# Early-fusion layer on one core: gating lora_B as the stationary operand, with permuted up projections

## The diff under test

lora_B is loaded with each of its LoRAs cut into eight groups of 128 output columns, one partition for a LoRA and a group. Four neighbouring columns by 32 ranks of this tile are the stationary operand of a product whose moving operand is the gate matrix `g8`, so that the ranks come out on partitions, in four blocks of 32, and no transposes or GpSimd copies are left. The output columns are then in another order, and `up` reads `up_w` through a view that puts them back; the bias is loaded in that order too. The gating and the whole fold are in tile 17. VectorE adds the rows of the first two layer-2 tiles ahead of a later tile's transposition, and it subtracts tile 3's low part within the first block's factors.

```diff
-    up_d = nc.dram_tensor("up_d", [2, NB * R8, NQR, D], F32, kind="Internal").ap()
+    up_d = nc.dram_tensor("up_d", [2, NB, RANK, D], F32, kind="Internal").ap()
...
+        bl_nat = place("bl_nat", [P, P, RANK], F32, S0 + 16 * KB)
+        bq_hi = place("bq_hi", [P, NB * R8, FOURS], F32R, S0)
+        bq_lo = place("bq_lo", [P, NB * R8, FOURS], F32R, X0 + 2 * KB)
...
+        UPS = FOURS // R8          # 4; FOURS = P // 4
...
-                    sp.dma_start(bias_r[96:97, :], bias.rearrange("(o n) -> o n", o=1)).then_inc(bias_in, 16)
+                    sp.dma_start(bias_r[96:97, :].rearrange("o (j e g) -> o j e g", j=4, e=R8),
+                                 bias.rearrange("(o e g j) -> o j e g", o=1, e=R8, j=4),
+                                 allow_slow_non_contiguous=True).then_inc(bias_in, 16)
...
+            own_b = lora_B.rearrange("n (e d) r -> (n e) d r", e=R8)
+                    pool.dma_start(bl_nat[:, 0:P - R8, :], own_b[:, 0:P - R8, :]).then_inc(lb_in, 16)
...
-            for c in range(OPB):
-                G.tensor_copy(bl_c[c][:, :, :], bl_nat[:, :, c, :]).then_inc(blc_ok, 1)
...
                 if g == T1 - 3:
-                    for c in range(1, OPB):
-                        b_out(c)
+                    for n in range(UPS):
+                        up_hi(n)
...
                 if g == T1 - 3:
                     lo_tile1(g + 1)
+                    up_lo(0)
+                    up_lo(1)
+                    up_lo(2)
                     dve.wait_ge(w2_in, 64)
-                    for j in range(5):
+                    split_fold(0)
+                    up_lo(3)
+                    for j in range(1, KC):
                         split_fold(j)
...
+                if T1 < g < T1 + 3:
+                    add_rows2(g - 1)
                 if g < T1 + 2:
                     newton(g + 3)
                 if T1 < g and g + 2 < TILES:
                     transposed(g + 2)
...
-                if g > T1:
+                if g > T1 + 2:
                     add_rows2(g - 1)
...
-                mm(side[n % 2][0:NB * R8, :], g8[:, :, :].rearrange("p b r -> p (b r)"),
-                   b_tr[:, :, k, half * P // 2:(half + 1) * P // 2, :].rearrange("p z o c -> p o z c"), start=True, stop=True).then_inc(bg_ps, 1)
+                for i in range(R8):
+                    four = 4 * (R8 * n + i)
+                    ins = mm(side[n % 2][:, :].rearrange("p (x g) -> p x g", g=R8)[:, :, i],
+                             bl_nat[:, four:four + 4, :].rearrange("p c r -> p (c r)"),
+                             g8[:, :, :].rearrange("p b r -> p (b r)"), start=True, stop=True)
+                ins.then_inc(bg_ps, 1)
...
                     elif g == T1 - 3:
-                        b_transposes(k)
                         if k == 0:
                             tile_transposes(g + 1)
-                        if k >= 3:
-                            fold(k - 3)
+                        if k < UPS:
+                            b_gating(k)
+                        for j in {2: (0,), 3: (1,), 4: (2,), 5: (3,), 6: (4, 5), 7: (6, 7)}.get(k, ()):
+                            fold(j)
                     elif g == T1 - 2:
-                        if k < 3:
-                            fold(5 + k)
                         if k == 4:
                             pe.wait_ge(fd_ev, 2 * KC)
                             tile_transposes(g + 1)
-                        if k % 2:
-                            b_gating(k - 1)
-                            b_gating(k)
...
-                    bt = batch_of(n)
+                    moved = up_w[0:KX, batch_of(n), :].rearrange("k (j e g) -> k e g j", j=4, e=R8)
...
-                        ins = mm(dst, AXT[n % 2][:, :], up_w[0:KX, bt, o:o + w], start=fresh, stop=n == last)
+                        ins = mm(dst, AXT[n % 2][:, :], moved[:, o // P:(o + w) // P, :, :], start=fresh, stop=n == last)
```

More of the change, by code:

```diff
@@ L68, in build_fusion_layer @@
     OPB = D // P
+    FOURS = P // 4
     taps = nc.dram_tensor("taps", [H, CH, D], F32, kind="Internal").ap()
@@ L229, in build_fusion_layer @@
         w2_in = sem("w2_in")
-        g8_ok, bsdup_ok, blc_ok = sem("g8_ok"), sem("bsdup_ok"), sem("blc_ok")
+        g8_ok, bsdup_ok = sem("g8_ok"), sem("bsdup_ok")
         ashi_ok, aslo_ok = sem("ashi_ok"), sem("aslo_ok")
@@ L235, in build_fusion_layer @@
         ag_ps, ag_ev = sem("ag_ps"), sem("ag_ev")
-        bt_ps, bt_ev = sem("bt_ps"), sem("bt_ev")
         bg_ps, bqhi_ok, bqlo_ok = sem("bg_ps"), sem("bqhi_ok"), sem("bqlo_ok")
@@ L359, in hop @@
                 sp.wait_ge(d_ok, t - T1 + 1)
-                if t == T1 + 1:
-                    sp.wait_ge(up_out[0], 64)
                 if t >= T1 + 2:
@@ L372, in up_load @@
                     sp.dma_start(up_w[row:row + RANK, batches, :].bitcast(F32),
-                                 up_d[z, 2 * R8 * s:2 * R8 * (s + 1)].rearrange("(b r) q o -> (r q) b o", b=2)).then_inc(up_in[s], 16)
+                                 up_d[z, batches].rearrange("b r o -> r b o")).then_inc(up_in[s], 16)
                 sp.dma_start(up_w[3 * RANK:KX, batches, :].bitcast(F32),
@@ L450, in _ @@
                     sp.dma_start(bias_d[1:2, :], bias_r[96:97, :]).then_inc(bi_out, 16)
-                if g == T1 - 2:
[L452 to L457, removed]
+                    for z, (done, src) in enumerate(((bqhi_ok, bq_hi), (bqlo_ok, bq_lo))):
+                        sp.wait_ge(done, UPS)
+                        for j in range(4):
+                            sp.dma_start(up_d[z, :, :, 2 * P * j:2 * P * (j + 1)].rearrange("b r o -> r b o"),
+                                         src[RANK * j:RANK * (j + 1), :, :].bitcast(F32).rearrange("r (b e) g -> r b (e g)", b=NB))\
+                              .then_inc(up_out[z], 16)
+                if g == T1 - 2:
+                    hop(T1)
                 if g == T1 - 1:
@@ L622, in _ @@
                     pool.wait_ge(wave_ok, NM)
-                    pool.dma_start(bl_nat[:, 0:NLORA - 1, :, :],
-                                   lora_B[0:NLORA - 1].rearrange("n (p c) r -> p n c r", c=OPB)).then_inc(lb_in, 16)
+                    pool.dma_start(bl_nat[:, 0:P - R8, :], own_b[:, 0:P - R8, :]).then_inc(lb_in, 16)
             pool.wait_ge(r_ok, NQ)
@@ L628, in _ @@
             pool.dma_start(a_nat[:, :, :], lora_A.rearrange("n (r q) i -> (n r) q i", q=NQR)).then_inc(la_in, 16)
-            pool.dma_start(bl_nat[:, NLORA - 1, :, :], lora_B[NLORA - 1].rearrange("(p c) r -> p c r", c=OPB)).then_inc(lb_in, 16)
+            pool.dma_start(bl_nat[:, P - R8:P, :], own_b[:, P - R8:P, :]).then_inc(lb_in, 16)
             pool.wait_ge(bs_in, 16)
@@ L641, in _ @@
                     ins.then_inc(aperm_ok, 1)
-            pool.wait_ge(lb_in, 32)
-            for c in range(OPB):
[L644 to L648, removed]
-                G.tensor_copy(bl_c[c][:, :, :], bl_nat[:, :, c, :]).then_inc(blc_ok, 1)
             pool.wait_ge(gemm_ok, T1)
@@ L844, in down_out @@
                 ins.then_inc(ag_ev, 1)
[L846 to L851, removed]
-            def up_hi(n):
[L854 to L858, removed]
+            def up_hi(n):
                 act.wait_ge(bg_ps, n + 1)
-                S.activation(bq_hi[k % 2][0:NB * R8, half * HALF:(half + 1) * HALF], side[n % 2][0:NB * R8, :], ACT.Copy)\
+                S.activation(bq_hi[:, :, R8 * n:R8 * (n + 1)], side[n % 2][:, :].rearrange("p (x g) -> p x g", g=R8), ACT.Copy)\
                  .then_inc(bqhi_ok, 1)
@@ L868, in weight_hi @@
                     act.wait_ge(bi_out, 32)
-                if n == NEARLY:
-                    act.wait_ge(bg_ps, 2 * NQR)
+                    act.wait_ge(bg_ps, UPS)
                 if j == 0:
@@ L878, in _ @@
                     stats(g - 1)
-                if g == T1 - 3:
-                    b_out(0)
                 if g == T1 - 2:
-                    up_hi(0)
-                    up_hi(1)
                     stats(g)
-                    up_hi(2)
                     normal(T1)
-                    up_hi(3)
+                    weight_hi(0)
+                    weight_hi(1)
                 if g in WAVES:
@@ L904, in _ @@
                 if g == T1 - 3:
-                    for c in range(1, OPB):
-                        b_out(c)
+                    for n in range(UPS):
+                        up_hi(n)
                 if g == T1 - 2:
[L908 to L911, removed]
+                    for n in range(2, NEARLY):
+                        weight_hi(n)
                 for q in TAPS.get(g, ())[1:]:
@@ L1108, in tables, with factors @@
                 dve.wait_ge(lead_ok, m + 1)
-            def factors(q):
+            def factors(q, tile=None):
                 m, hs = q // QB, slice(HS * (q % QB), HS * (q % QB + 1))
@@ L1127, in factors @@
                 outer(t4, w1 + NB1, NB0).then_inc(rmul_ok, 1)
+                if tile is not None:
+                    lo_tile1(tile)
```

(32 more changed lines are left out.)

## What the kernel has to compute

```python
# 16 x 160 rows of 1024; 8 batches of 320 rows; 16 LoRAs of rank 32
h = concatenate([s4d_kernel(x, ...), txt], axis=1)
h = h + einsum('bsk,nk->bsn', layernorm(h), w_masked)
y = layernorm(h)
base  = y @ kernel + bias
A_eff = einsum('bn,nri->bri', gate, lora_A)
B_eff = einsum('bn,nor->bor', gate, lora_B)      # (8, 1024, 32)
Ax    = einsum('bri,bti->btr', A_eff, y_flat)
delta = einsum('bor,btr->bto', B_eff, Ax)
delta = delta + (shared LoRA of the same form)
out = h + base + delta
```

## Baseline

| what | value |
|---|---|
| median of 3 runs | 579.94 us (579.74 to 580.39) |
| time of the profiled execution | 579.29 us |
| span of the profiled execution | 577.5 us |
| TensorE busy | 558.9 us, 97% |
| VectorE busy | 390.8 us, 68% |
| ScalarE busy | 302.4 us, 52% |
| GpSimd busy | 83.4 us, 14% |
| chain that ended last, by engine | TensorE 83%, VectorE 8%, ScalarE 4%, DMA 3% |

### Profiler output for the unedited kernel

How to read it: one execution, slowest core, us unless ns; L and a number is a source line. 1 busy time by engine, 2 the same in 40 slices (tenths; PEclk the granted TensorE clock), 3 DMA queues, 4 the chain that set the end, 5 groups by cost and what they waited for, 6 DMA issues and landing times.

```text
span 577.5 us, 8481 instructions
## 1 busy us (share of the span) xinstructions
PE 558.9 (97%) x3270; PEld 489.5 (85%) x3270; DVE 390.8 (68%) x615; ACT 302.4 (52%) x512; POOL 83.4 (14%) x143
## 2 busy tenths in 40 slices
PE   3999999999999999999999997999999999999998
PEld 2899788888888888888856896999999999999997
DVE  7987999999589999462568945554554544655422
ACT  3986367459336833374578963433454434444110
POOL 5883121211111132123000000000000000000000
PEclk9999999999999999999999998999999999999999
DMA  8941043333432378859227796645443355432311
GB/s 312 358 142 74 26 139 128 109 111 109 147 110 73 110 228 230 278 188 326 100 73 158 213 214 165 157 138 132 160 129 111 109 141 156 142 109 74 91 55 74
DMA packets 51141, 85.17 MB, mean 147 GB/s; under 512 B 5163, under 2 KB 36267, under 8 KB 50974
## 3 DMA queue, kind: packets, MB, share of 16 engines
q1 hardware_dynamic: 50414, 80.44, 46.0%
q0 software_dynamic: 688, 4.19, 2.3%
HBM read 42.67 MB, written 31.47 MB: 128 GB/s over the span
## 4 chain that ended last, share of the span: by engine, by line
PE 83%; DVE 8%; ACT 4%; DMA 3%; SPq 1%; issue 1%; ACTq 0%; DVEq 0%
PE acc L1437 20%; PE acc L1439 20%; PE acc L1438 20%; PE side L1462 5%; PE tp L1437 3%; PE tp L1438 3%; PE tp L1439 3%; PE tp L1414 3%; DMA q_t<-d_t 1%; DVE w_lo L1228 1%; DMA w_nat<-in_L_attn_weight_dram 1%; DVE dT L1039 1%; PE side L1546 1%; PE acc L1669 1%; PE side L1569 1%
## 5 line engine op out<-in xcount | busy, mean ns | idle before, releaser
L1437 PE MATMUL acc<-w_hi,d_hi 128*128 128x512 f32 (+3 forms) x672 | 248.8, 370 | 5.0 <-DVE h_t L1343 3.4
L1439 PE MATMUL acc<-w_hi,d_lo 128*128 128x512 f32 (+3 forms) x672 | 241.8, 360 | 0.0
L1438 PE MATMUL acc<-w_lo,d_hi 128*128 128x512 f32 (+3 forms) x672 | 241.3, 359 | 0.0
L1437 PEld LDWEIGHTS acc<-w_hi,d_hi 128*128 128x128 f32 x672 | 126.9, 189 | 19.6 <-issue 6.8
L1439 PEld LDWEIGHTS acc<-w_hi,d_lo 128*128 128x128 f32 x672 | 126.8, 189 | 19.0
L1438 PEld LDWEIGHTS acc<-w_lo,d_hi 128*128 128x128 f32 x672 | 127.0, 189 | 10.0
L612 POOL TENSOR_TENSOR ltmp<-c_im,lead 128x1024 f32<-128x1024 f32 x15 | 31.5, 2100 | 146.8 <-DVE left L1143 105.7
L778 ACT ACTIVATE kst<-side 128x512 f32<-128x512 f32 x32 | 18.9, 598 | 55.8 <-PE side L1462 55.7
L1039 DVE STREAM_TRANSPOSE dT<-q_t 128x1024 f32<-128x1024 f32 x20 | 45.4, 2271 | 3.8 <-DMA q_t<-d_t 3.2
L1439 PE MATMUL tp<-w_hi,d_lo 128*128 128x256 f32 x160 | 45.1, 282 | 0.0
L1437 PE MATMUL tp<-w_hi,d_hi 128*128 128x256 f32 x160 | 45.1, 282 | 0.0
(11 more groups left out here) (200 smaller groups left out, 852.8 us busy)
## 6 DMA issues: line engine op xcount, KB each, us to landing
q_t<-d_t SPq DMA_DIRECT2D x80, 128.0 KB, 3.3
out_dram<-h_t SPq DMA_DIRECT2D x19, 512.0 KB, 3.8
taps<-kst SPq DMA_DIRECT2D x16, 512.0 KB, 4.1
h_t<-taps SPq DMA_DIRECT2D x16, 512.0 KB, 3.4
mid_x<-h_t SPq DMA_DIRECT2D x16, 512.0 KB, 4.1
h_t<-mid_x SPq DMA_DIRECT2D x16, 512.0 KB, 4.8
m_nat<-in_L_attn_mask_dram SPq DMA_DIRECT2D x8, 512.0 KB, 7.5
w_nat<-in_L_attn_weight_dram SPq DMA_DIRECT2D x8, 512.0 KB, 6.5
```

The costliest lines, as they stand in the source:

```text
L1437: mm(dst, l_hi, r_hi, start=start, stop=False)
L1438: mm(dst, l_hi, r_lo, start=False, stop=False)
L1439: return mm(dst, l_lo, r_hi, start=False, stop=stop)
```

## Forecast, written ahead of the run

It took TensorE to bound the kernel and summed 4.5 + 2.2 - 2.0 + 5.1 + 0.6 = 10.4 us of gains, less 1 us for unseen waits, predicting 570.5 us, with a range of 566 to 582 us.

## On the chip

Faster: a run takes 1.2% less time than it did.

The changed kernel takes 572.66 us (572.36 to 573.25, 4 runs) against 579.84 us (579.24 to 580.39, 4 runs): a ratio of 0.9878, 95% interval [0.9861, 0.9895]. The profiled span falls from 577.5 to 570.9 us.

The account below looks back on a forecast made before the run.

Parts of the forecast that it names:

- the 1 us that it took off for waits that it didn't see: Whole kernel: 1 us taken off the 10.4 us sum of gains, for unseen waits.
- The wait ahead of tile 22: Layer 2: the new order of additions removes TensorE's 3.4 us idle and the low clock's 1.7 us, 5.1 us together.
- a gain of 4.5 us: lora_B preparation, tiles 17 and 18: 32 fp32 products of 6.7 us replace 11.2 us of transposes and products.
- 2.2 us of waits in tile 18: Tile 18: folds stand behind copies and statistics; these 2.2 us of waits go.
- 2 us for new waits in tile 17: Tile 17: two folds at once wait for their VectorE additions, estimated to give 2 us back.
- the 4.7 of the sum: Tiles 17 to 19: 4.5 us from preparation plus 2.2 of waits gone, less 2.0 of new waits.
- the strongest way to the other side: Up projections: strided up_w reads at half rate add about 11.3 us, giving about 581 us; no separate chance given.
- tile 3's subtraction: Layer 1, early: moved ahead of two VectorE products of the first block, it ends a 0.6 us TensorE wait.

## Afterwards

### Why the prediction was right, and where its terms were off

The prediction was 570.5 us, in a range of 566 to 582 us, and the time is 572.66 us. **The main cause of the 7.2 us is that TensorE no longer stands still ahead of tile 22: an idle stretch of 3.4 us, and a low clock behind it that cost about 1.7 us. The rest is 3.3 us less in tiles 17 to 19, the last of layer 1, where the LoRA weights are prepared; the strided up projections take some 2 us back.** That the forecast came within 2.2 us is in part luck: three of its terms were too favourable, by 1.4, 0.6 and 2.2 us, as told below, and the 1 us that it took off for waits that it didn't see hid a part of that, though the largest miss was no wait.

The wait ahead of tile 22, the third tile of layer 2. It can start once VectorE has added the rows of tile 20, which free the accumulator. The prediction gave the end of this wait 5.1 us and put it down to the new order, in which VectorE adds these rows ahead of a later tile's transposition. The size is right, and the order is enough by itself: put alone into the kernel before, it gave 574.65 us, 5.2 us less, with TensorE busy and the clock at 1.00 in that stretch. But in the changed kernel it is hardly needed: with the additions put back behind the transpositions that kernel took 573.35 us (572.18 to 573.94, against 572.36 to 573.25), waited about 0.2 us there and kept its clock. The prediction missed that the lighter preparation of lora_B reaches that far. ScalarE and VectorE come sooner to the later tile, the transfer that its transposition waits for is issued 11.4 us ahead of tile 22's turn instead of 10.3 us, and its slowest part lands in 5.2 us instead of 7.8 us. The rows of tile 20 were then added at 345.2 us, only just in time for tile 22's start at 345.36 us. So the two halves of the change remove the same wait, and their gains overlap: the order alone gives 5.2 us, everything without the order 6.5 us, both together 7.2 us. The 0.7 us between the last two lie within the spread of the runs. What shortened the landing was not tested.

The preparation. The prediction replaced 3.8 us of transposes and 7.4 us of gating by gating of 6.7 us, a gain of 4.5 us, and took 2.2 us of waits in tile 18 as gone, where the fold of the shared LoRA into the layer-2 weight stood behind copies and statistics. (The rows that it names show only the time; the chain of waits has ScalarE at a copy and statistics from 288.47 to 294.47 us and the next fold at 297.20 us.) The new gating takes four times 1.73 us, so 4.3 us are gained, and tile 18 takes 11.5 us with TensorE busy throughout. It allowed 2 us for new waits in tile 17, and this term was too small: tile 17 takes 26.0 us with about 22.5 us of work, so 3.5 us are waits. Two folds at once make TensorE wait for VectorE's additions, at two places and about 1.2 us each, and a third wait stands where an addition is queued behind the subtraction of the last gated part. Tiles 17 to 19 thus gain 3.3 us, not the 4.7 of the sum. With the fold spread over two tiles again the kernel took 571.90 us: the waits for two folds at once went, but 0.9 us came back as a wait of tile 19 for its low part (the rest that VectorE subtracts for the split of float32), which VectorE began at the same time as in the changed kernel, 305.7 us.

The strided up projections. The prediction left them out of the sum and named them as the strongest way to the other side, at twice the time for 11.3 us of products, about 581 us. (48 times 0.23 us make 11.0 us.) The mechanism is there, the size is not: 512 columns take 441 ns instead of 397 and 256 columns 305 instead of 281, which is 24 times 93 ns, or 2.2 us. With `up_w` read in its stored order, which leaves the low-rank part of the output in other columns, the kernel took 570.48 us, 2.2 us less than the changed one. This is the missing term: 10.4 us without it is 8.2 us with it. The Trainium skill (Advanced Engine Details and Errata, section SBUF Cachelines) says that accesses which each fall on another 16-byte line are penalised; the trace agrees, with 11% on the recorded duration of 512 columns, and 17% on their pace in the chain of waits (0.28 us against 0.24).

The early part. The prediction gave 0.6 us for tile 3's subtraction, moved ahead of two of VectorE's elementwise products for the convolution kernel's first block: TensorE had waited 0.6 us for it. The wait is gone and TensorE's products at 91.67 us start 0.4 us earlier, at 91.26 us, but those at 101.65 us start at 101.70 us: between the two TensorE now waits for a later tile's low part. Nothing of it is left at tile 17, which starts at 270.53 us against 270.57 us.

With the measured terms, 3.3 us from tiles 17 to 19, 5.1 from the wait and its clock and 2.2 for the up projections taken off, 6.2 us of the 6.6 us between the two spans are accounted for; 0.4 us is not assigned.

### What to carry to other kernels

When two parts of a change lie ahead of the same wait, their gains don't add: try each alone and each left out, and count the wait once. Where an engine that is not the bottleneck gets a shorter queue, follow it to the next transfer that it starts; a wait tens of microseconds later can end by that alone. Before a reordering is taken as free, price the access that it moves: here the transposes that were saved came back in part as a strided read in every later tile.

### What the runs showed of the hardware

The up projections' moving operand, four-byte elements read four at a time with 1 KB between them and each next four 4 bytes on, ran far above half the rate of the contiguous one: 0.28 us for 512 columns against 0.24 us, at the full clock, and 93 ns more for each 1,024 columns in products of 512 and 256.

Between 20 us and the last products, the granted clock of the six profiles fell in one place only, behind the 3.4 us wait in the kernel before: 0.83 in the mean over 10 us. Products of 512 columns there took 0.38 to 0.43 us in the chain of waits, from 351.6 to 355.1 us, against 0.24 us, which is near the lower of its two levels, 1.2 GHz. In the kernels without that wait it was 1.00 in the same stretch.

The bias is now gathered by 1,024 elements of four bytes, and the packets under 512 bytes rise from 5,163 to 6,190; ScalarE starts on the bias at 259.44 us in both kernels, so no time is seen to be lost by it here.
